# Two attention layers on one core: the turned output is scaled by ScalarE and added by GpSimd, and the split value rows get sixteen places

**Profiler page.** The page is one execution under the profiler, slowest core; times in us unless marked ns, Lnnn a source line. Parts: engine busy times, 40 slices in busy tenths (PEclk is TensorE's granted clock), DMA queues, the critical chain, the costliest instruction groups (busy, mean ns, idle before and its releaser), DMA issues. The chain is left out here.

```text
span 2604.6 us, 35453 instructions
## 1 busy us (share of the span) xinstructions
PE 2450.7 (94%) x12284; PEld 2042.1 (78%) x12284; DVE 2123.9 (82%) x2773; ACT 1724.9 (66%) x2348; POOL 1491.6 (57%) x892
## 2 busy tenths in 40 slices
PE   6799999999999969999999999977999999999996
PEld 5688888888888867888888888756788888888874
DVE  5899999999999545888888888884688888888887
ACT  5999999999999654555555555653455555555554
POOL 4899999999999700444444444450144454444456
PEclk9899999999999989999999999998999999999999
DMA  3322222222222151556655655676155665566576
GB/s 117 108 94 91 93 95 91 95 93 92 92 94 82 45 188 49 186 165 207 194 176 196 194 181 192 217 251 242 32 181 183 196 206 188 189 206 199 181 239 201
DMA packets 139457, 398.40 MB, mean 153 GB/s; under 512 B 13072, under 2 KB 54800, under 8 KB 137232
## 3 DMA queue, kind: packets, MB, share of 16 engines
q1 hardware_dynamic: 137952, 395.36, 46.8%
q10 hardware_dynamic: 1328, 0.79, 0.1%
HBM read 366.74 MB, written 29.36 MB: 152 GB/s over the span
## 5 line engine op out<-in xcount | busy, mean ns | idle before, releaser
L91 PE MATMUL l0b_acc<-l_h_parts,l0b_turned_hi 128*128 128x512 f32 x1984 | 727.1, 405 | 19.1 <-POOL l0b_turned_lo L614 19.0
L614 POOL TENSOR_TENSOR l0b_turned_lo<-l0b_turned,l0b_turned_hi 128x1024 fp32r<-128x1024 f32 x256 | 614.5, 2418 | 45.3 <-ACT l0b_turned_hi L651 43.4
L92 PE MATMUL l0b_acc<-l_h_parts,l0b_turned_lo 128*128 128x256 f32 x1984 | 558.4, 281 | 0.0
L91 PEld LDWEIGHTS l0b_acc<-l_h_parts,l0b_turned_hi 128*128 128x128 f32 x1984 | 376.0, 190 | 112.2 <-POOL l0b_turned_lo L614 29.2
L1251 POOL TENSOR_TENSOR g0b_sum_wide<-g0b_sum_wide,g0b_slab 128x512 f32<-128x512 f32 x194 | 251.3, 1295 | 275.3 <-DVE g0b_masked_psum L1366 267.5
L1251 POOL TENSOR_TENSOR g1b_sum_wide<-g1b_sum_wide,g1b_slab 128x512 f32<-128x512 f32 x194 | 253.0, 1304 | 247.4 <-DVE g1b_masked_psum L1366 239.1
L92 PEld LDWEIGHTS l0b_acc<-l_h_parts,l0b_turned_lo 128*128 128x128 f32 x1984 | 374.3, 189 | 0.9
L651 ACT CAST l0b_turned_hi<-l0b_turned 128x1024 fp32r<-128x1024 f32 x256 | 268.0, 1047 | 67.3 <-PE l0b_acc L92 50.1
L1283 ACT CAST g_parts<-g1b_masked_psum 128x1024 fp32r<-128x1024 f32 x128 | 130.2, 1017 | 162.1 <-DVE g1b_masked_psum L1366 132.4
L1283 ACT CAST g_parts<-g0b_masked_psum 128x1024 fp32r<-128x1024 f32 x128 | 130.2, 1017 | 158.8 <-DVE g0b_masked_psum L1366 114.1
L80 PE MATMUL g1b_acc<-g_parts,g1b_wh_ring 128*128 128x512 f32 x512 | 202.4, 395 | 17.0 <-issue 15.7
(11 more groups left out here) (251 smaller groups left out, 6043.2 us busy)
## 6 DMA issues: line engine op xcount, KB each, us to landing
g_adj_ring<-in_adj_blocks_dram SPq DMA_DIRECT2D x256, 512.0 KB, 5.0
l_adj_ring<-in_adj_quads_dram SPq DMA_DIRECT2D x128, 512.0 KB, 3.3
g0b_wh_ring<-wh_rows SPq DMA_DIRECT2D x128, 512.0 KB, 4.1
g1b_wh_ring<-wh_rows SPq DMA_DIRECT2D x128, 512.0 KB, 4.2
wh_rows<-g_parts SPq DMA_DIRECT2D x16, 1024.0 KB, 4.9
l0b_x_in<-in_x_dram SPq DMA_DIRECT2D x32, 128.0 KB, 2.1
x_rows<-l0b_x SPq DMA_DIRECT2D x32, 128.0 KB, 2.1
all_early<-x_rows SPq DMA_DIRECT2D x8, 512.0 KB, 6.0
```

Source lines behind the costliest of these rows:

```text
L91: pe.matmul(out, lhs_hi, rhs, start=first, stop=False)
L92: return pe.matmul(out[:, width:], lhs_lo, rhs[:, :width], start=False, stop=False)
L614: pool.tensor_tensor(turned_lo[:, m % PART_RING, :, :], turned[:, m % TURN_RING, :, :], turned_hi[:, m % PART_RING, :, :].bitcast(F32), AL ...
```

**Old kernel.**

| what | kernel before |
|---|---|
| time, median of 3 | 2607.56 us |
| profiled execution: its own time, and its span | 2606.61 us, 2604.6 us |
| mean granted clock of TensorE (1 is full) | 0.983 |
| TensorE matmul, busy | 2450.7 us (94%) |
| VectorE, busy | 2123.9 us (82%) |
| ScalarE, busy | 1724.9 us (66%) |
| GpSimd, busy | 1491.6 us (57%) |
| store of one quad's value rows, 1024 KB, 16 of them, issue to landing | 4.9 us (median) |
| read of one chunk's value rows, 512 KB, 128 in each layer, issue to landing | 4.1 and 4.2 us |

**Task.**

```python
def _gat_layer(x, W, adj):
    proj = x @ W
    Wh, Ws = jnp.split(proj, 2, axis=-1)
    scores = Wh @ Ws.T
    a = jax.nn.softmax(scores, axis=-1) * adj
    out = a @ Wh
    out = out + x
    return jax.nn.leaky_relu(out, NEG_SLOPE)
...
h = jnp.maximum(_layernorm(x, axis=-1), 0.0)
x = x + _L1_gnn_ref(h, adj, L1_gnn_W_stack)     # two _gat_layer in a row
```

**Patch.** VectorE no longer drains the turned output. ScalarE scales each half by the inverse total into a new tile `out_scaled`, at the end of its part of the step in which the half is turned. GpSimd adds `out_scaled` to the layer's rows `y`, one instruction for the block, one step later; the leaky ReLU and the residual come one step later than before. In stage a the split value rows have sixteen places instead of four, so that neither ScalarE nor SyncE waits for a store before the next. The places share memory with the score tiles of stage b, and ScalarE waits for all stores before it writes the fifth chunk of scores.

```diff
--- before.py
+++ after.py
@@ -905,12 +905,10 @@
             ROWS = opening.ROWS
             OUTS = TURNS * D // BANK
             w_in, rows = opening.w_in, opening.rows
+            wh_stage = mem.sbuf("wh_stage", [P, QUADS * OUTS, CHUNK, 2, D], F32R)
             w_hi = mem.sbuf("w_hi", [P, KT, D], F32R)
             w_lo = mem.sbuf("w_lo", [P, KT, D], F32R)
             w_turned = mem.sbuf("w_turned", [P, 2 * KT, D])
-            STAGES = 2 * OUTS
-            wh_stage = parts[:].rearrange("p a u t n -> p (a u t n)").rearrange(
-                "p (s t h d) -> p s t h d", t=CHUNK, h=2, d=D)
 
             vt_psum = mem.psum("vt_psum", [P, 2, KT, BANK])
             out_psum = mem.psum("out_psum", [P, OUTS, BANK])
@@ -932,15 +930,14 @@
             mix_psum = w_psum[:, 0:KT, :]
 
             def wh_to(c, o, high):
-                return wh_stage[:, (OUTS * c + o) % STAGES, :, 0 if high else 1, :]
+                return wh_stage[:, OUTS * c + o, :, 0 if high else 1, :]
 
             with nc.Block() as block:
                 @block.sync
                 def _(sp):
                     def store_wh(c):
                         sp.wait_ge(out_lo_made, OUTS * (c + 1))
-                        wait(sp, wh_stored, 16 * c)
-                        stage = wh_stage[:, (c % 2) * OUTS:(c % 2 + 1) * OUTS, :, :, :].bitcast(F32)
+                        stage = wh_stage[:, c * OUTS:(c + 1) * OUTS, :, :, :].bitcast(F32)
                         sp.dma_start(wh_dram[:, c, :], stage.rearrange("p o t h d -> p (o t h d)")
                                      ).then_inc(wh_stored, 16)
 
@@ -975,7 +972,6 @@
                         act.copy(mix_hi[:], mix_psum).then_inc(mix_hi_made, 1)
 
                     def out_high(c):
-                        wait(act, wh_stored, 16 * (c - 1))
                         for o in range(OUTS):
                             act.wait_ge(out_ready, OUTS * c + o + 1)
                             act.copy(wh_to(c, o, True), out_psum[:, o, :]).then_inc(out_hi_made, 1)
@@ -1102,6 +1098,7 @@
             turned_out = mem.sbuf("turned_out", [P, KT, BLOCK])
             extra_in = mem.sbuf("extra_in", [P, SUBS, D]) if residual is not None else None
             y = mem.sbuf("y", [P, SUBS, D])
+            out_scaled = mem.sbuf("out_scaled", [P, SUBS, D])
 
             BANKS = 3
             side_psum = mem.psum("side_psum", [P, BANKS, BANK])
@@ -1130,6 +1127,7 @@
             out_copied = mem.sem("out_copied")
             out_turned = mem.sem("out_turned")
             scaled = mem.sem("scaled")
+            added = mem.sem("added")
             leaky_made = mem.sem("leaky_made")
             y_made = mem.sem("y_made") if residual is not None else leaky_made
             y_out = mem.sem("y_out")
@@ -1141,7 +1139,7 @@
             TURN_MAX, TURN_SUM = PER, PER - 1 + TO_WEIGH
             COPY_OUT, TURN_OUT, DRAIN = TURN_SUM + 1, (TURN_SUM + 2, TURN_SUM + 3), TURN_SUM + 4
             STEPS = CHUNKS + TO_WEIGH
-            ENDS = STEPS + 5
+            ENDS = STEPS + 6
             Q_AT = PER // 2
 
             def block_at(n, offset):
@@ -1251,6 +1249,13 @@
                                 pool.tensor_tensor(sum_wide[:], sum_wide[:], tile_of(c, e), ALU.add
                                                    ).then_inc(summed, 1)
 
+                    def add_rows(b):
+                        pool.wait_ge(v_in_sem, LOADS * (b + 1))
+                        if norm is not None:
+                            pool.wait_ge(norm.normed, T + SUBS * (b + 1))
+                        pool.wait_ge(scaled, SUBS * (b + 1))
+                        pool.tensor_tensor(y[:], out_scaled[:], y[:], ALU.add).then_inc(added, 1)
+
                     def add_residual(b):
                         pool.wait_ge(leaky_made, b + 1)
                         pool.tensor_tensor(y[:], y[:], extra_in[:], ALU.add).then_inc(y_made, 1)
@@ -1259,6 +1264,9 @@
                         if 0 <= n - TO_SPLIT < CHUNKS:
                             add_up(n - TO_SPLIT)
                         b = block_at(n, DRAIN)
+                        if b is not None:
+                            add_rows(b)
+                        b = block_at(n, DRAIN + 1)
                         if b is not None and residual is not None:
                             add_residual(b)
 
@@ -1268,6 +1276,8 @@
                         act.wait_ge(max_step, CHUNK * c + e + 1)
                         if e == 0:
                             wait(act, summed, CHUNK * (c - SLOTS + 1))
+                        if c == EARLY and e == 0:
+                            act.wait_ge(wh_stored, 16 * QUADS)
                         act.copy(tile_of(c, e), bank("score", CHUNK * c + e)).then_inc(score_taken, 1)
 
                     def exponential(c):
@@ -1277,8 +1287,6 @@
 
                     def high_part(c):
                         act.wait_ge(weighted, c + 1)
-                        if c == 0:
-                            act.wait_ge(wh_stored, 16 * QUADS)
                         wait(act, products, c - 1)
                         act.copy(part_hi[:, c % 2, :, :], masked_psum[:]).then_inc(hi_made, 1)
 
@@ -1294,13 +1302,23 @@
                         for i in range(SUBS):
                             norm.apply(act, y[:, i, :], SUBS * b + i)
 
+                    def drain(b, k):
+                        if k == 0:
+                            act.wait_ge(total_step, 2 * b + 2)
+                            wait(act, added, b)
+                        act.wait_ge(out_turned, 2 * b + k + 1)
+                        for i in range(SUBS // 2):
+                            sub = k * SUBS // 2 + i
+                            act.activation(out_scaled[:, sub, :], bank("out", 2 * b + k)[:, i * D:(i + 1) * D], ACT.Copy,
+                                           scale=inverse[:, sub:sub + 1]).then_inc(scaled, 1)
+
                     def copy_out(b):
                         act.wait_ge(products, PER * (b + 1))
                         wait(act, out_turned, 2 * b)
                         act.copy(turned_out[:], acc[:]).then_inc(out_copied, 1)
 
                     def leak(b):
-                        act.wait_ge(scaled, SUBS * (b + 1))
+                        act.wait_ge(added, b + 1)
                         act.activation(y[:], y[:], ACT.Prelu, alpha=SLOPE_1).then_inc(leaky_made, 1)
 
                     q_high(0)
@@ -1322,7 +1340,11 @@
                             exponential(n - TO_SHIFT)
                         if n < CHUNKS:
                             take_tile(n, 0)
-                        b = block_at(n, DRAIN)
+                        for k in range(2):
+                            b = block_at(n, TURN_OUT[k])
+                            if b is not None:
+                                drain(b, k)
+                        b = block_at(n, DRAIN + 1)
                         if b is not None:
                             leak(b)
 
@@ -1380,20 +1402,6 @@
                         dve.wait_ge(total_step, 2 * b + 1)
                         dve.reciprocal(inverse[:], total[:]).then_inc(total_step, 1)
 
-                    def drain(b, k):
-
-                        if k == 0:
-                            dve.wait_ge(total_step, 2 * b + 2)
-                            dve.wait_ge(v_in_sem, LOADS * (b + 1))
-                            if norm is not None:
-                                dve.wait_ge(norm.normed, T + SUBS * (b + 1))
-                        dve.wait_ge(out_turned, 2 * b + k + 1)
-                        for i in range(SUBS // 2):
-                            sub = k * SUBS // 2 + i
-                            dve.scalar_tensor_tensor(out=y[:, sub, :], in0=bank("out", 2 * b + k)[:, i * D:(i + 1) * D],
-                                                     scalar=inverse[:, sub:sub + 1], in1=y[:, sub, :], op0=ALU.mult,
-                                                     op1=ALU.add).then_inc(scaled, 1)
-
                     def q_low(b):
                         for m in range(KT):
                             dve.wait_ge(q_hi_made, KT * b + m + 1)
@@ -1409,10 +1417,6 @@
                             join_max(n - 1, 1)
                         if 0 <= n - TO_SHIFT < CHUNKS:
                             shift(n - TO_SHIFT)
-                        for k in range(2):
-                            b = block_at(n, TURN_OUT[k])
-                            if b is not None:
-                                drain(b, k)
                         b = block_at(n, Q_AT)
                         if b is not None and b + 1 < BLOCKS:
                             q_low(b + 1)
```

**After the run.** Run time went down by 1.4%.

The changed kernel takes 2570.01 us (median of 4 runs, 2569.04 to 2574.35) against 2608.22 us: 38.2 us less, ratio 0.9857, 95% interval 0.984 to 0.9874. The span of the profiled execution went from 2604.6 to 2567.3 us.

The account below looks back on a forecast made before the run. The prediction took TensorE, 94% busy, to bound stage b. Its terms, 17.5 us (stage b) + 9 (stage a) - 4.8 (layer ends) = 21.7 us won, gave 2586 us, with a range of 2575 to 2597 us.

Parts of the forecast that it names:

- 4.8 us lost at the ends of the layers: At each layer's end, no other work hides the drain; the separate GpSimd addition costs 2.4 us, twice.
- the stage a term: Stage a: TensorE waits 14.1 us for the split rows; own places remove that, DMA crowding leaves 9 us won.
- The stage b term: Stage b: TensorE's stall goes in all 28 steps in which output is turned, winning 8.9 + 8.6 = 17.5 us.
- the stall that the prediction looked at: Stage b, output-turning step: ScalarE copies the score tile late, so TensorE, wanting that bank back, stands 0.66 us.
- The 94% that the prediction gave for TensorE in stage b: Stage b: TensorE is 94% busy and hardly waits except in a block's two output-turning steps.
- with the drain gone from VectorE: Stage b: VectorE's maximum comes about 2.2 us earlier (1.36 + 0.88), more than the stall, so the stall goes.
- The way to a slower time: Stage b waits reach 1.2 us in 28 steps (+15 us), DMA takes stage a's gain, ends cost 5: about 2627 us.

**Why the prediction was wrong.**

The prediction said 2586 us (2575 to 2597) from three terms: 17.5 us won in stage b, where the drain (scaling the turned output and adding it to the rows) leaves VectorE; 9 us won in stage a, where the split value rows get places of their own; and 4.8 us lost at the ends of the layers, where nothing hides the added GpSimd instruction. Measured by stretches were 22.4 us, 18.4 us and 4.8 us, and the time was 2570.0 us. The direction and the three causes held. The step that failed is the size of the stage a term: 9 us counted, 18.4 us measured, which is 9.4 of the missing 16 us. The stage b term was 4.9 us too small. The last steps of stage b won another 1.5 us, no more than they vary between executions.

**Main cause of the gain.** Stage a went at the pace of stores made one after another out of too few places, 5.0 us for a quad of 512 rows, and now goes at 3.75 us; stage b lost time because the drain stood ahead of a maximum in VectorE's order. With the sixteen places alone the kernel took 2591.8 us against 2608.6; with the drain moved alone 2592.7; with both 2570.0.

**Stage a: "I count 9 us" of 14.1.** The prediction took TensorE's recorded waits (7.4 + 6.7 us) as the most that could be won, and took off 5 us because stores and row reads would crowd the DMA engines. Both were wrong.
- The waits of one engine are no ceiling when another chain sets the pace. Of the 14.1 us of waits 13.0 went (7.2 us in layer g1, 5.8 in g0), and TensorE's busy time fell by another 5.4 us (from 36.75 to 33.67 us in layer g1, from 38.45 to 36.10 in g0): 10.3 and 8.1 us, the whole gain. With it the granted clock in stage a rose from 0.89 to 0.95 in g1 and from 0.85 to 0.91 in g0, means between its two levels of 1.2 and 2.4 GHz. What raised the clock is not shown. That the longer busy time was not what bound the stage is: with 48 more matmuls in each stage a TensorE was busy 4.7 and 4.8 us more, the stages grew by 1.0 and 0.7 us, and the kernel took 2607.3 us against 2608.1. The right estimate was the pace of the stores: from the first issue to the last 36.0 us before in layer g1 (1775.39 to 1811.4) and 25.7 after (1758.58 to 1784.3), 10.3 us less. Now TensorE is busy for 33.67 of the stage's 36.0 us.
- The crowding was there and cost TensorE nothing that is seen: a store landed after 5.9 to 6.0 us (medians) instead of 4.9, and the DMA share rose from 0.66 and 0.72 to 0.75 and 0.82, but no wait for the row reads appears after the change. With two stores in flight from the old four places the kernel took 2603.6 us; with two in flight from eight places 2592.6. So letting two stores overlap was worth 3.5 and 3.7 us of stage a, the places beyond the fourth the rest, and eight suffice.

**Stage b: "8.9 + 8.6 = 17.5 us".** The mechanism was right: the stall went. Two errors in its size went opposite ways. Of those waits 5.3 us (2.7 + 2.6) belong to other steps and stayed. And the steps in which both a drain and a score tile fall are 12 in a layer, 24 and not 28, because the last two blocks are drained when no scores are left. Between the first and the last turned maximum, where only these steps wait (layer g0, before; two waits stand under another tile's name):

```profile
PE g0b_side_psum L80 <- ACT g0b_slab L1271: 5.9, 10, 0.7
PE g0b_side_psum L80 <- ACT all_early L1271: 1.2, 2, 0.6
```

But each stall cost more than its row says: the bulk of stage b won 11.2 us in 12 steps, 0.93 us each, where the waits record 7.1 us in 12, 0.59 each. The rest is in TensorE's recorded busy time, which fell by 4.1 us in layer g0 (692.61 to 688.54). In the stall that the prediction looked at, the matmul at 2170.59 (0.66 us of idle time recorded before it) stands between these two:

```profile
2169.54 0.39 PE L82 MATMUL g1b_acc<-g_parts,g1b_wh_ring 128*128 128x512 f32 x1
2170.93 0.40 PE L81 MATMUL g1b_side_psum<-g1b_q_block,g_vt_hi 128*128 128x512 f32 x1
```

At the usual 0.225 us from start to start that is (1.05 - 0.225) + (0.34 - 0.225) = 0.94 us lost, where the row records 0.66. A matmul is drawn 0.39 us long while the next starts after 0.225, so the drawn end hides 0.165 us of the gap, and the start after the stalled one comes 0.115 us late as well. The Trainium skill, Perfetto Trace Analysis, section "Summary: the profiler window per engine type", says that the end of a TensorE instruction is an estimate; these rows agree. (The 94% that the prediction gave for TensorE in stage b is its share of the whole program; in the bulk of stage b it was 98%, 692.61 of 703.9 us.)

**Order, not load.** The prediction reasoned that the stall goes "with the drain gone from VectorE". It goes as well when the drain stays there and is only put behind the maximum: 2586.5 us, 22.1 us faster, more than the moved drain alone won (15.9 us). Doing the drain twice in the old place cost 28 us. The Trainium skill, TensorE: Matmul & The Clock Gate, section "Architectural detail: the array is 16× 32×32, not 1× 128×128", calls the queues of ScalarE and VectorE strictly first in, first out; both runs agree.

**The ends.** The 4.8 us lost were right: from the last turned output on, the layers took 10.2 us instead of 7.8 and 10.9 instead of 8.5. At the end of layer g0 ScalarE's four scalings took 1.57 us against VectorE's 1.66 for scaling and adding, and GpSimd's addition 2.34 us on top. With the last block of each layer left on VectorE the ends were 7.9 and 8.4 us again.

**The way to a slower time** that the prediction feared (ScalarE's passes delaying the score copies, and crowded DMA eating the gain of stage a) did not come about: the passes, 0.84 us for a half, come behind the copy that TensorE needs, and ScalarE is busy for only 68% of the span after the change.

**What to carry to other kernels.**

Where a stage is paced by a chain (here a place is filled, stored, and filled again), estimate the change by the pace of that chain against the pace of the next one (5.0 against 3.75 us a quad), not by the idle time of the busiest engine: here that engine's busy time fell too, by 5.4 us beside 13.0 us of waits. Before moving work off an engine because another waits for it, try putting it behind what is waited for: the same drain, later in VectorE's order, won all of stage b's gain and lost nothing at the ends. Size a stall of TensorE by the starts of its matmuls, not by the idle time recorded before them: 0.94 against 0.66 us here.

**What the runs showed of the hardware that was not expected.**

- Stores of 1 MB that overlap move more in the same time than one at a time: issued every 3.75 us they landed after 5.9 to 6.0 us, against 4.9 us with one every 5.0 us. In stage a of layer g1 the DMA engines moved 309 GB/s instead of 250, all transfers together.
- Filling TensorE's waits in stage a with 48 more matmuls raised its busy share from 0.76 to 0.84 in layer g0 and from 0.79 to 0.88 in g1, and its granted clock only from 0.85 to 0.87 in g0; in g1 it stayed at 0.89.
